# Self attention of a decoder layer: the probabilities' scale computed on ScalarE instead of GpSimd, and a new order of two GpSimd subtractions

## What was changed

In causal (self) attention GpSimd no longer makes the scale; ScalarE makes it with an `activation` of kind Copy directly in front of the instruction that uses it, with the same waits. Cross attention keeps the scale on GpSimd. In GpSimd's step, `rope_low` now stands ahead of `piece_low`.

```diff
+        act_passed = s("act_passed")
...
@@ gpsimd, half()
-                    pool.wait_ge(recip_done, n + 1)
-                    wait_from(pool, split_done, n - 3)
-                    stand_apart(pool, pool_passed)
-                    unit = PSCALE if flag is None else flag[:, b:b + 1]
-                    nc.gpsimd.tensor_scalar(rs[:, j % 4:j % 4 + 1], rc[:, j % 4:j % 4 + 1], unit, 1.0, ALU.mult,
-                                            ALU.mult).then_inc(scale_done, 1)
+                    if not causal:
+                        pool.wait_ge(recip_done, n + 1)
+                        wait_from(pool, split_done, n - 3)
+                        stand_apart(pool, pool_passed)
+                        nc.gpsimd.tensor_scalar(rs[:, j % 4:j % 4 + 1], rc[:, j % 4:j % 4 + 1], flag[:, b:b + 1], 1.0,
+                                                ALU.mult, ALU.mult).then_inc(scale_done, 1)
+                    for kind, i, job, _ in slot_jobs(h, j - 3, first, last):
+                        if causal and kind == "proj" and proj[i][0] != "v":
+                            rope_low(h + 1, 1 - b, i)
                     piece = step_pieces(kv, b, j, isinstance(kv, int) and kv == kv_heads - 1)
                     if piece:
                         piece_low(*piece)
...
-                    for kind, i, job, _ in slot_jobs(h, j - 3, first, last):
-                        if causal and kind == "proj" and proj[i][0] != "v":
-                            rope_low(h + 1, 1 - b, i)
...
@@ scalar, split_high()
+                if causal:
+                    act.wait_ge(recip_done, n + 1)
+                    wait_from(act, split_done, n - 3)
+                    stand_apart(act, act_passed)
+                    nc.scalar.activation(rs[:, j % 4:j % 4 + 1], rc[:, j % 4:j % 4 + 1], ACT.Copy,
+                                         scale=PSCALE).then_inc(scale_done, 1)
                 act.wait_ge(scale_done, n + 1)
```

## What the kernel has to compute

```python
q = apply_rope((x @ wq).reshape(b, s, 16, 128), cos, sin)
k = apply_rope((x @ wk).reshape(b, s, 4, 128), cos, sin)
v = (x @ wv).reshape(b, s, 4, 128)
...
scores = jnp.einsum('bhqd,bkhd->bhqk', q, k) / np.sqrt(HD)
scores = jnp.where(causal[None, None], scores, jnp.finfo(scores.dtype).min)
probs = jax.nn.softmax(scores, axis=-1)
out = jnp.einsum('bhqk,bkhd->bqhd', probs, v).reshape(b, s, H * HD)
return out @ wo
```

## The kernel as it stood

| | |
|---|---|
| median of 3 runs | 1423.73 us (1422.32 to 1424.42) |
| profiled execution, own time | 1429.73 us |
| profiled execution, span | 1428.1 us |
| TensorE (PE) busy | 1314.9 us (92%) |
| VectorE (DVE) busy | 1023.8 us (72%) |
| ScalarE (ACT) busy | 808.1 us (57%) |
| GpSimd (POOL) busy | 365.0 us (26%) |
| self attention's scale (`sa_rs`) on GpSimd | 128 times, median 212 ns, from 724.0 to 1030.8 us |

### Profiler output for the unedited kernel

How to read it: one execution, slowest core, us unless ns; L and a number is a source line. 1 busy time by engine, 2 the same in 40 slices (tenths; PEclk the granted TensorE clock), 3 DMA queues, 4 the chain that set the end, 5 groups by cost and what they waited for, 6 DMA issues and landing times. The chain is left out here.

```text
span 1428.1 us, 24560 instructions
## 1 busy us (share of the span) xinstructions
PE 1314.9 (92%) x7925; PEld 710.8 (50%) x7925; DVE 1023.8 (72%) x1966; ACT 808.1 (57%) x1460; POOL 365.0 (26%) x602
## 2 busy tenths in 40 slices
PE   7988999999999999998789999999868999999983
PEld 4444444444444444443345554555335556666751
DVE  5847777777777777778788887878776656666636
ACT  5437666666666666667456565765734444555422
POOL 5402020101011111103376473654325000000042
PEclk9999999999999999999999999999979999999987
DMA  8627676767576757597253633535486965667641
GB/s 252 181 70 147 125 138 118 143 117 154 107 151 114 150 111 151 106 185 139 83 113 66 139 73 79 124 64 105 91 237 210 284 168 177 219 221 240 232 130 61
DMA packets 451868, 206.18 MB, mean 144 GB/s; under 512 B 401088, under 2 KB 415424, under 8 KB 451776
## 3 DMA queue, kind: packets, MB, share of 16 engines
q1 hardware_dynamic: 448640, 196.67, 59.0%
q0 software_dynamic: 2560, 8.39, 1.8%
q10 hardware_dynamic: 576, 0.00, 0.0%
HBM read 87.38 MB, written 16.45 MB: 73 GB/s over the span
## 5 line engine op out<-in xcount | busy, mean ns | idle before, releaser
L1593 DVE SCALAR_TENSOR_TENSOR X<-xa_SC,xa_rs,X 128x1024 f16<-128x1024 f32 x128 | 164.3, 1284 | 98.5 <-issue 97.8
L1397 ACT ACTIVATE X<-xa_SC,xa_rs 128x1024 f16<-128x1024 f32 x128 | 147.1, 1149 | 110.3 <-POOL xa_rs L1058 110.3
L1257 PE MATMUL xa_psS<-xa_KT,xa_QT 128*128 128x512 f16 x768 | 186.4, 379 | 6.0 <-DVE xa_mn L1635 4.6
L1269 PE MATMUL att_psO<-wide,xa_V 128*128 128x512 f16 x768 | 172.6, 382 | 8.3 <-DMA wide<-X 8.3
L1058 POOL TENSOR_SCALAR xa_rs<-xa_rc,flag 128x1 f32<-128x1 f32 x128 | 34.2, 267 | 517.8 <-DVE xa_rc L1586 517.8
L1635 DVE CUSTOM_DVE_ANT_0 xa_SC<-xa_psS,maskb 128x1024 f32<-128x1024 f32 x128 | 155.0, 1211 | 5.3 <-PE xa_psS L1257 3.1
L1419 ACT ACTIVATE xa_SC<-xa_SC,xa_mn 128x1024 f32<-128x1024 f32 x128 | 145.4, 1136 | 14.3 <-DVE xa_mn L1635 14.2
L1269 PEld LDWEIGHTS att_psO<-wide,xa_V 128*128 128x128 f16 x768 | 74.4, 98 | 102.8 <-issue 17.2
L1257 PEld LDWEIGHTS xa_psS<-xa_KT,xa_QT 128*128 128x128 f16 x768 | 73.4, 98 | 90.6 <-DVE xa_mn L1635 9.4
L2134 PE MATMUL rmoe_psG<-rmoe_XGT,W 128*128 128x352 f16 (+6 forms) x768 | 109.2, 292 | 4.6 <-DVE causal L2265 2.6
L2134 PE MATMUL rmoe_psU<-rmoe_XGT,W 128*128 128x352 f16 (+6 forms) x768 | 109.8, 292 | 2.2 <-issue 2.2
(11 more groups left out here) (320 smaller groups left out, 2258.0 us busy)
## 6 DMA issues: line engine op xcount, KB each, us to landing
first<-in_L_ffn_w_dram SPq DMA_DIRECT2D x12, 2048.0 KB
W2raw<-in_L_ffn_w_dram SPq DMA_DIRECT2D x8, 2048.0 KB, 9.3
expert_rows_dram<-zeros SPq DMA_DIRECT2D x10, 512.0 KB, 5.1
xa_WPraw<-in_L_xattn_Wq_dram SPq DMA_DIRECT2D x8, 512.0 KB, 11.2
xa_WOraw<-in_L_xattn_Wo_dram SPq DMA_DIRECT2D x8, 512.0 KB, 4.8
first<-in_L_ffn_wq_dram SPq DMA_DIRECT2D x4, 1024.0 KB, 7.6
first<-in_L_ffn_wo_dram SPq DMA_DIRECT2D x4, 1024.0 KB, 5.6
first<-in_L_ffn_w_dram SPq DMA_DIRECT2D x8, 512.0 KB, 4.4
```

What stands on the lines that cost most here:

```text
L1257: last = nc.tensor.matmul(psS[j % NSC][:, c:c + cw], QT[b][:, hq, g, t * P:(t + 1) * P], KT[b][:, hk, c:c + cw], start=(q == 0), stop=(q = ...
L1269: last = nc.tensor.matmul(psO[:, c:], V[b][:, hv, blk, :], PT[g % NPT][:, blk, hp, c:], start=(blk + q == 0), stop=(blk == NBLK - 1 and q ...
L1397: nc.scalar.activation(PN[j % NPN][:, 0:w // P, 0, :], by_block(SC[j % NSC], w), ACT.Identity, scale=rs[:, j % 4:j % 4 + 1]).then_inc(norm ...
L1593: nc.vector.scalar_tensor_tensor(out=PN[j % NPN][:, 0:w // P, 1, :], in0=by_block(SC[j % NSC], w), scalar=rs[:, j % 4:j % 4 + 1], in1=PN[j ...
```

## A guess before measuring

The prediction took TensorE as the limit in the middle of self attention, with room only in two thin stretches. It summed 1423.7 - 2.0 (hand-overs) + 1.7 (ScalarE instructions) = 1423.4 us, range 1418.0 to 1429.0.

## Measured

Change in run time: +0.84%.

The changed kernel took 1434.32 us (median of 11 runs, 1430.06 to 1437.91) against 1423.42 us (11 runs, 1411.57 to 1426.25) for the kernel before: 1.0084 times the time, 95% interval [1.0062, 1.0106]. It is slower by 0.84%, about 12 us by the ratio and 10.9 us by the medians.

A forecast was written before the change was run, and what follows sets the result against it.

The forecast's parts named there:

- the change only reorders GpSimd: Self attention, GpSimd: moving the rotated low parts ahead of the weight pieces only reorders an engine with idle time; counted 0.
- ScalarE's new instruction: Self attention: 128 small ScalarE instructions, estimated 0.29 us each, cost about 1.7 us over six steps of the weight-piece thin stretch.
- the prediction's own way to a slower time: Weight-piece stretches and last half become ScalarE-bound, some 20 more steps at 0.29 us: 1429 us; slower by over 0.2%: 0.28.
- the hand-over from GpSimd to ScalarE: Self attention: removing 128 hand-overs, 22.0 us of ScalarE waits, gives back perhaps a tenth, about 2 us.
- TensorE is full in the middle of the stage: Self attention, 820 to 860 us: TensorE busy 38.84 us of 40, so most removed ScalarE waiting was slack and gives nothing.
- the long wait of TensorE near 748 us: Thin stretch, 740 to 780 us: 4.43 us wait halves, clock stays up, about 4 us gained; faster by over 0.2%: 0.29.

## Review

### Why the prediction was wrong

The forecast was no change, 1423.4 us in a range of 1418 to 1429; the changed kernel took 1434.32 us against 1423.42 us, 1.0084 times [1.0062, 1.0106]. The main cause is the wait for the reciprocal that left GpSimd together with its scale. It had held GpSimd's sums and subtractions (1.2 to 1.3 us each) back until VectorE was at its low parts of the probabilities (`sa_PN`, with two inputs in SBUF) or just past them. Without it they start earlier, and the low parts that begin while GpSimd runs are slowed: the 128 of them went from 77.3 to 86.9 us. At one place near 811 us, for example, a GpSimd subtraction started 0.73 us behind the start of a low part before and 0.60 us ahead of it in the changed kernel, and the low part took 0.60 and 0.96 us. With that wait alone put back, and the scale left on ScalarE, the subtraction started 0.26 us behind the low part, which took 0.60 us again; all 128 took 77.1 us and the kernel 1424.53 us, 1.0006 times [0.9989, 1.0022].

Four kernels, all with the new order on GpSimd, separate the two parts of the change (time as a ratio to before, each about ±0.2%, so a difference of two is good to about ±0.3%, 4 us). Those with no scale at all use the reciprocal itself, and leave out the factor of 1024 and its division behind the product with V:

| | GpSimd waits for the reciprocal | GpSimd free | cost of the freedom |
|---|---|---|---|
| scale on ScalarE | 1.0006 | 1.0084 (the change) | 0.78%, 11 us |
| no scale at all | 0.9965 | 1.0041 | 0.76%, 11 us |
| cost of ScalarE's instruction | 0.41%, 6 us | 0.43%, 6 us | |

- That the change only reorders GpSimd, which has idle time, and so counts 0: this is the step that failed. GpSimd's idle time was real (before, 116.5 us of waits for the reciprocal between 720 and 1036 us), but that wait also set when GpSimd ran. The order itself was rightly counted as 0: alone in the kernel before it gave 1.0011 [0.999, 1.0032], and the changed kernel with the old order took 1.0095 [1.0069, 1.0121]. What I left out is that a wait was taken away, and that VectorE was anything but indifferent to GpSimd's timing: 11 us. The trace of before had the sign in it: a low part of 128 keys took 0.33 us at one place (816.34 us) and 0.81 us at another, where it began inside a GpSimd subtraction that ran from 746.27 to 747.42 us:

```profile
746.27 1.15 POOL L1032 TENSOR_TENSOR first<-first 128x512 f16<-128x512 f32 x1
...
746.76 0.81 DVE L1593 SCALAR_TENSOR_TENSOR sa_PN<-sa_SC,sa_rs,sa_PN 128x128 f16<-128x128 f32 x1 [1.01 <-ACT sa_PN L1397]
```

- That ScalarE's new instruction costs about 1.7 us, in six steps of one thin stretch: this was mis-sized. The pairs of the table give 6 us, about as much as the prediction's own way to a slower time, which had ScalarE bind in some 20 more steps; where in the stage they fall, no run shows. The instruction, estimated at 0.29 us, takes 188 ns, and ScalarE's next one, the high part, starts 0.22 us behind its start (at 811.42 and 811.64 us in the changed kernel). The same instruction added to the kernel before, beside GpSimd's scale, gave 1427.24 us, 1.0021 [1.0003, 1.004]; there part of it lay inside ScalarE's wait for GpSimd's scale, which fell from 25.1 to 10.6 us.
- That the hand-over from GpSimd to ScalarE, taken away, gives back 2 us: it seems to give more. With no scale anywhere and GpSimd held as before, the kernel took 1418.48 us, 0.9965 [0.9946, 0.9983], about 5 us less. This includes the new order and GpSimd's own work for the scale, so it is not shown that ScalarE's waits of 25.1 us alone gave it.
- The sum in these sizes is 1423.4 - 5 + 6 + 11 = 1435 us. It must come out near the measured 1434.3 us, as its terms are differences of these same kernels. What it does show is that the costs add up, within the noise: the missing wait costs 0.78% with the scale on ScalarE and 0.76% without any.
- That TensorE is full in the middle of the stage, so that little there matters: this hid the path. TensorE was busy 38 to 39 us of 40 there, but in four of the eight halves of 16 steps through which self attention goes it waited for the low part of a head's output (6.1 us in all before, 8.9 us after), which VectorE makes at the end of a run of rotation products and low parts. From the mask of a half's first step to the second such low part in that half, VectorE took 142.6 us before and 147.5 us after, summed over the last seven halves; within it the low parts of the probabilities grew by 10.0 us (29.1 to 39.1), of which VectorE's idle time took up about half. With the wait put back the same sum was 142.5 us.
- That the long wait of TensorE near 748 us might shrink by half and the clock stay up there, for 4 us less: neither came. The wait went from 4.43 to 5.18 us and the clock from 740 to 780 us from 0.91 to 0.89. With GpSimd's wait put back it was 5.20 us in a kernel without the loss, so this wait is no part of the loss.

Which low parts are slow is shown by start times (those of GpSimd are rough in these traces). Counted over the 128 in each trace, against the shortest of the same width: after, 53 start while a GpSimd sum or subtraction runs, and they are 18.0 us too long in all, 0.34 us each; in 26, GpSimd starts while they already run, and they lose 0.02 us each; the other 49 lose 0.01 us each. Before, 43 started inside one, for 8.7 us. With the wait put back there are 21 (8.1 us), and 62 that started first. Without any scale, 64 start inside one with GpSimd free (19.6 us) and 34 with the wait (9.1 us). The rotation products of VectorE, which read PSUM and one operand in SBUF, stayed at 0.68 to 0.70 us throughout, though 53 of the 120 in the changed kernel started while a GpSimd sum or subtraction ran. No other group of VectorE or ScalarE with 5 us of work or more moved its mean by more than 7 ns. This agrees with the Trainium skill, "SBUF — State Buffer", section "Who interferes with whom": a VectorE instruction with two SBUF inputs contends with a GpSimd instruction that reads SBUF, over a port pair that is locked to one of them, and the order of issue decides which one is blocked. The recorded starts follow that order but for a few close calls: with the wait put back, three low parts of 512 keys that started in the last 0.1 us of one GpSimd instruction, 0.05 to 0.06 us ahead of the next, lost to that one (1.76 to 1.87 us), and four that started 0.06 to 0.07 us ahead did not (0.75 us).

One thing is left open: how the 11 us come about from the slower low parts. The paths that were followed show less, 4.9 us on VectorE and 2.8 us in TensorE's waits, and how the rest divides between other waits and the clock is not shown. In the profiled execution of the changed kernel TensorE was granted half speed (1.2 of 2.4 GHz) for 20.5 us between 724 and 1036 us, 13.7 us before and 13.7 us with the wait put back; but it was 10.2 us without any scale and with GpSimd free, where the low parts were slow as well. The mean granted clock of the changed kernel ran from 0.969 to 0.976 over its executions, and no run holds the clock fixed.

### What to carry to other kernels

A wait may do two things: protect data, and set the pace of an engine. Before an instruction is moved off an engine, ask what that engine will do in the time it used to wait, and which instruction of another engine it will then run into. If only the work is to go, try keeping the wait: here it was worth 11 us and cost no instruction on the engine. And read the durations of the untouched engines after a change, not only their waits; here a mean that grew with the same shapes (604 to 679 ns) was the trace of the collision.

### What the runs showed of the hardware

- Who starts first decides, but for close calls. A VectorE low part of 384 keys kept 0.60 us with a GpSimd subtraction starting 0.26 us into it, and the subtraction took 1.36 us where the same one took 1.16 us before; another of 128 keys, which started 0.50 us into a GpSimd sum, took 0.93 instead of 0.33 us. One of 512 keys started in the last 0.10 us of one GpSimd instruction and had to let the next one pass too; it took 1.87 us where the shortest of its width took 0.73.
- A clearly slowed low part ends at a fixed distance behind the GpSimd instruction that it met: 0.15, 0.28, 0.41 and 0.55 us for 128, 256, 384 and 512 keys in the traces before and after. That is 0.18 to 0.19 us less than its undisturbed 0.33, 0.46, 0.60 and 0.73 us, as if only its first 0.18 us could run beside GpSimd and the rest had to come behind.
- A ScalarE instruction on a 128x1 operand took 188 ns, and the ScalarE instruction that used its result started 0.22 to 0.32 us behind its start (median 0.22) where no other wait came between.
- 128 such instructions, 24.1 us of work on an engine that was busy 23 to 29 us of 40, cost 6 us of the kernel's time (good to about 4 us), and 3 us where ScalarE also waited for GpSimd, with part of them inside that wait.
